# Future values summed on TensorE, two chunks in flight, and another engine for attention's turned sums

### What does this kernel compute?

```python
sm = softmax(full_attn)               # causal scores, and F=4 future ones
unpadded_future = sm[:, :, rows, cols_f]
future_x = einsum('bhtf,bhtfd->bhtd', unpadded_future, v_future)
causal_x = einsum('bhts,bhsd->bhtd', sm_causal, v)
new_x = (causal_x + future_x).transpose(0, 2, 1, 3).reshape(B, T, D)
return new_x @ W_proj.T
```

### Which lines change?

In `attention`, DVE in place of ACT copies the turned sums to ND, in one instruction per half in place of four; it does so among its reductions of the next group's maxima (the second half of group g-2 and the first half of group g-1). DVE also takes the next group's first two maxima before it negates the shift. `attention_output` has its 8 chunks written out without loops, with two buffers of VF, FP, PF, X1 and of a new tile OW. The exponentials are scaled by the reciprocal of the denominator before they weigh the values; ND's numerator times that reciprocal goes to OW. The sum over the four future positions and OW is formed by PE: where one transpose per batch stood, there are five matmuls against the identity that accumulate in PSUM. The feed-forward products of chunk i-1 are issued among the turning and projection of chunk i. The shift is one DVE instruction of 256 elements per chunk in place of four of 64. The result of the second feed-forward product lies in banks 0 and 1, and GELU of chunk i-1 and the copy of chunk i's turned rows alternate on ACT.

```diff
-            credit(dve, [top_done, shift_done, neg_done])
+            credit(dve, [top_done, shift_done, neg_done, nd_out])
+
+            def sums_kept(b, g, half):
+
+                if g < 0:
+                    b, g = b - 1, g + NG
+                dve.wait_ge(of_t, b * (2 * NG) + (2 * g + half + 2))
+                nd = c.ND[:, bass.ds(b * NC + HB * half, HB), GH * g:GH * g + GH, :]
+                src = c.PS[:, bank_of["sums", half], :].rearrange("p (n h r) -> p n h r", n=HB, h=GH)
+                nc.vector.tensor_copy(nd, src[:, :, :, 0:HS + 1]).then_inc(nd_out, 1)
...
-            def group(b, g, last_one):
-
-                reduce(b, g, range(2, NM))
+            def group(b, g, last_one, first_batch):
+
+                reduce(b, g, range(2, LEAD))
+                if g >= 2 or not first_batch:
+                    sums_kept(b, g - 2, 1)
+                reduce(b, g, range(LEAD, LEAD + 24))
+                if g >= 1 or not first_batch:
+                    sums_kept(b, g - 1, 0)
+                reduce(b, g, range(LEAD + 24, NM))
                 dve.wait_ge(max_taken, (b * NG + g + 1) * NM + 2)
...
                 dve.wait_ge(shift_t, done(b, NG, g))
                 dve.wait_ge(r2, before(b, NG, g))
                 nc.vector.tensor_scalar(c.SH[:, 0, :], c.PS[0:NC * GH, bank_of["shift", 0], 0:P], -1.0, None, ALU.mult
                                         ).then_inc(neg_done, 1)
 
-                if not last_one:
-                    reduce(b, g + 1, range(2))
-
             dve.wait_ge(max_taken, 2)
             reduce(0, 0, range(2))
-            with dve.Fori(0, B - 1) as b:
+            for g in range(NG):
+                group(0, g, False, True)
+            with dve.Fori(0, B - 2) as k:
                 for g in range(NG):
-                    group(b, g, False)
+                    group(k + 1, g, False, False)
             for g in range(NG):
-                group(B - 1, g, g == NG - 1)
+                group(B - 1, g, g == NG - 1, False)
+            sums_kept(B - 1, NG - 2, 1)
+            sums_kept(B - 1, NG - 1, 0)
+            sums_kept(B - 1, NG - 1, 1)
...
-            def sums_kept(b, g, half):
-
-                act.wait_ge(of_t, (b * NG + g) * 2 + half + 2)
-                nd = c.ND[:, bass.ds(b * NC + HB * half, HB), GH * g:GH * g + GH, :]
-                src = c.PS[:, bank_of["sums", half], :].rearrange("p (n h r) -> p n h r", n=HB, h=GH)
-                for h in range(GH):
-                    last = nc.scalar.copy(nd[:, :, h, :], src[:, :, h, 0:HS + 1])
-                last.then_inc(nd_out, 1)
 
             with act.Fori(0, B) as b:
...
             def shift(i):
...
+            def scale(i):
+                pf = c.PF[:, i % 2, :, :]
+                dve.wait_ge(s["exp"], i + 1)
+                if i:
+                    dve.wait_ge(s["scaled"], i)
+                    dve.wait_ge(s["o"], i)
+                nc.vector.tensor_reduce(c.DEN[:, :, :], pf.rearrange("p b (f h) -> p b h f", f=NF), X_AXIS, ALU.add
+                                        ).then_inc(s["den"], 1)
+                dve.wait_ge(s["den"], i + 1)
+                nc.vector.tensor_tensor(c.DEN[:, :, :], c.DEN[:, :, :], N5[:, :, i, :, HS], ALU.add
+                                        ).then_inc(s["den_both"], 1)
+                dve.wait_ge(s["den_both"], i + 1)
+                nc.vector.reciprocal(c.DEN[:, :, :], c.DEN[:, :, :]).then_inc(s["rec"], 1)
+                dve.wait_ge(s["rec"], i + 1)
+                nc.vector.tensor_tensor(pf.rearrange("p b (f h) -> p b f h", f=NF),
+                                        pf.rearrange("p b (f h) -> p b f h", f=NF),
+                                        bcast(c.DEN[:, :, :].unsqueeze(2), [P, B, NF, H1]), ALU.mult
+                                        ).then_inc(s["scaled"], 1)
+                if i >= 2:
+                    dve.wait_ge(s["o_t"], nth(i - 2, 1))
+                nc.vector.tensor_tensor(c.OW[:, i % 2, :, :].rearrange("p b (h d) -> p b h d", d=HS),
+                                        N5[:, :, i, :, 0:HS],
+                                        bcast(c.DEN[:, :, :].unsqueeze(3), [P, B, H1, HS]), ALU.mult
+                                        ).then_inc(s["o"], 1)
+
+            def weighed(i):
+                dve.wait_ge(s["scaled"], i + 1)
+                dve.wait_ge(vf_loaded[i % 2], stored(i // 2))
+                for b in (0, 1, 2):
+                    last = weigh(nc.vector, i, b)
+                    if b:
+                        last.then_inc(s["weighed"], 1)
...
+            for i in range(NC + 1):
+                if i + 1 < NC:
+                    scale(i + 1)
+                    weighed(i + 1)
+                if i < NC:
+                    first_residual(i)
+                    stats(i)
+                if i:
+                    second_residual(i - 1, 0)
+                if i < NC:
+                    apply(i, 0)
+                    apply(i, 1)
+                if i:
+                    second_residual(i - 1, 1)
+                if i + 2 < NC:
+                    shift(i + 2)
 
         @block.gpsimd
...
+                nc.scalar.activation(c.GE[:, h, :, :], c.PS[:, 4 + 2 * h:6 + 2 * h, :].rearrange(
+                    "p k (a n) -> p (k a) n", a=2), ACT.Gelu).then_inc(s["gelu"], 1)
+
+            exponent(0)
+            exponent(1)
+            for i in range(NC + 1):
+                for h in range(2):
+                    if i < NC:
+                        output(i, h)
+                    if i:
+                        gelu(i - 1, h)
+                if i < NC:
...
+            def turn(i, h):
+                pe.wait_ge(s["weighed"], nth(i, h))
+                if h == 1:
+                    pe.wait_ge(s["weighed_pool"], i + 1)
+                pe.wait_ge(s["o"], i + 1)
+                if i:
+                    pe.wait_ge(s["o_out"], nth(i - 1, h))
+                if i >= 2:
+                    pe.wait_ge(s["y"], nth(i - 2, h))
+                for n, b in enumerate(HALF_BATCHES[h][2]):
+                    parts = [c.OW[:, i % 2, b, :]] + [c.FP[:, i % 2, b, f, :] for f in range(NF)]
+                    for f, part in enumerate(parts):
+                        last = nc.tensor.matmul(c.PS[:, h, n * P:(n + 1) * P], part, c.IDENT[:, :],
+                                                start=(f == 0), stop=(f + 1 == len(parts)))
+                last.then_inc(s["o_t"], 1)
...
+                last.then_inc(s["down"], 1)
+
+            pe.wait_ge(s["loaded"], 16 * len(loads))
+            for i in range(NC + 1):
+                if i < NC:
+                    turn(i, 0)
+                if i:
+                    up(i - 1, 0)
+                if i < NC:
+                    turn(i, 1)
+                    project(i, 0)
+                if i:
+                    up(i - 1, 1)
+                if i < NC:
+                    project(i, 1)
+                if i:
+                    down(i - 1, 0)
+                    down(i - 1, 1)
+                if i < NC:
+                    turn_normal(i, 0)
+                    turn_normal(i, 1)
...
                     c.WP, c.W1, c.W2 = t.sb("WP", [P, D]), t.sb("W1", [P, F1]), t.sb("W2", [P, NB1, D])
-                    c.H, c.VF, c.FP = (t.sb("H2", [P, B, D]), t.sb("VF2", [P, B, NF * D]),
-                                       t.sb("FP2", [P, B, NF, D]))
-                    c.PF, c.DEN, c.X1 = (t.sb("PF", [P, B, NF * H1]), t.sb("DEN2", [P, B, H1]),
-                                         t.sb("X1", [P, B, D]))
+                    c.H, c.VF, c.FP = (t.sb("H2", [P, B, D]), t.sb("VF2", [P, 2, B, NF * D]),
+                                       t.sb("FP2", [P, 2, B, NF, D]))
+                    c.PF, c.DEN, c.X1 = (t.sb("PF", [P, 2, B, NF * H1]), t.sb("DEN2", [P, B, H1]),
```

More of the change, by code:

```diff
@@ L1424, in attention_output @@
 def attention_output(nc, m, c, dram, scratch):
[L1427 to L1435, removed]
+    names = ("loaded", "vf_even", "vf_odd", "h_loaded", "less", "exp", "den", "den_both", "rec", "scaled", "o", "weighed",
+             "weighed_pool", "o_t", "o_out", "proj", "x1", "stats", "moments", "var_eps", "rstd", "normed",
+             "turned", "z_ready", "up", "gelu", "down", "y", "gated", "res")
+    s = {n: m.sem("ao_" + n) for n in names}
+    nth = lambda i, h: 2 * i + h + 1
+    vf_loaded = (s["vf_even"], s["vf_odd"])
     X4 = c.X[:, :, :].rearrange("p (b n) d -> p b n d", b=B)
@@ L1457, in _ @@
         def _(sp):
[L1458 to L1466, removed]
+            for i in range(NC):
+                if i >= 2:
+                    sp.wait_ge(s["weighed"], nth(i - 2, 1))
+                    sp.wait_ge(s["weighed_pool"], i - 1)
+                sp.dma_start(c.VF[:, i % 2, :, :], scratch.vf[:, i, :, :].rearrange("b p n -> p b n")
+                             ).then_inc(vf_loaded[i % 2], 16)
+                if i:
+                    sp.wait_ge(s["x1"], nth(i - 1, 1))
```

(206 more changed lines are left out.)

63 lines of the change are left out of this document (20 added, 43 removed).

### Where does the old version spend its time?

The page is one execution under the profiler, slowest core; times in us unless marked ns, Lnnn a source line. Parts: engine busy times, 40 slices in busy tenths (PEclk is TensorE's granted clock), DMA queues, the critical chain, the costliest instruction groups (busy, mean ns, idle before and its releaser), DMA issues. The chain is left out here.

```text
span 1810.3 us, 36724 instructions
## 1 busy us (share of the span) xinstructions
PE 1463.5 (81%) x12848; PEld 869.6 (48%) x12848; DVE 1166.5 (64%) x2742; ACT 716.1 (40%) x1073; POOL 429.5 (24%) x733
## 2 busy tenths in 40 slices
PE   4876999999999477489989989979955666398797
PEld 3443566666666233223333333333314553297597
DVE  3897455555554588587767767767708984565467
ACT  2221222222221243546556556656653332514414
POOL 1454000000000233411322322222222332516401
PEclk8898899999999788869999989999977786699899
DMA  4100000000000133331111121120012213611203
GB/s 124 28 0 1 1 0 0 0 0 0 0 0 1 55 108 119 111 56 20 25 33 19 21 37 19 19 37 2 2 44 81 83 39 100 143 50 50 48 4 49
DMA packets 91956, 69.29 MB, mean 38 GB/s; under 512 B 50081, under 2 KB 72481, under 8 KB 91553
## 3 DMA queue, kind: packets, MB, share of 16 engines
q1 hardware_dynamic: 90992, 66.75, 15.1%
q10 hardware_dynamic: 816, 0.59, 0.1%
HBM read 43.79 MB, written 23.13 MB: 37 GB/s over the span
## 5 line engine op out<-in xcount | busy, mean ns | idle before, releaser
L1142 DVE TENSOR_REDUCE MP<-PS 128x1 f32<-128x512 f32 (+3 forms) x768 | 383.5, 550 | 144.1 <-PE PS L1286 93.0
L1259 ACT ACTIVATE PT<-PS 128x1024 f32<-128x1024 f32 (+3 forms) x384 | 291.6, 812 | 166.7 <-PE PS L1332 166.2
L1282 PE MATMUL PS<-KS,QS 96*128 96x512 bf16 (+3 forms) x768 | 241.0, 348 | 46.8 <-DMA KS<-qk_parts 22.6
L1332 PE MATMUL PS<-QS,KS 99*128 99x512 bf16 (+3 forms) x768 | 192.0, 334 | 20.5 <-ACT PT L1259 10.1
L1215 POOL TENSOR_SCALAR_AFFINE_SELECT PT<-PT 128x256 f32<-128x256 f32 x256 | 102.1, 407 | 401.1 <-ACT PT L1259 399.3
L680 DVE TENSOR_TENSOR HH<-PS,SG 128x1024 f32<-128x1024 f32 x72 | 88.2, 1224 | 146.5 <-PE PS L774 135.6
L1282 PEld LDWEIGHTS PS<-KS,QS 96*128 96x128 bf16 x768 | 72.1, 99 | 226.6 <-DVE MP L1142 121.7
L728 ACT ACTIVATE SG<-PS 128x1024 f32<-128x1024 f32 x72 | 72.9, 1023 | 254.8 <-PE PS L768 254.7
L1309 PE MATMUL PS<-PT,VG 128*32 128x512 f32 (+3 forms) x1536 | 166.5, 506 | 5.6 <-POOL PT L1215 4.9
L757 PEld LDWEIGHTS PS<-WD,HH 128*128 128x128 f32 x1152 | 138.7, 192 | 30.6 <-issue 30.6
L774 PE MATMUL PS<-HT,WU 128*128 128x512 f32 x288 | 137.3, 599 | 10.7 <-DVE HH L680 10.7
(11 more groups left out here) (277 smaller groups left out, 2439.7 us busy)
## 6 DMA issues: line engine op xcount, KB each, us to landing
future_v<-VF SPq DMA_DIRECT2D x8, 1024.0 KB, 4.4
VF<-future_v SPq DMA_DIRECT2D x8, 1024.0 KB
qk_parts<-PARTS SPq DMA_DIRECT2D x24, 256.0 KB, 2.6
QS<-qk_parts SPq DMA_DIRECT2D x96, 64.0 KB
KS<-qk_parts SPq DMA_DIRECT2D x96, 64.0 KB
XR<-ht_mid SPq DMA_DIRECT2D x8, 512.0 KB, 19.5
h<-H SPq DMA_DIRECT2D x8, 256.0 KB, 2.4
H<-h SPq DMA_DIRECT2D x8, 256.0 KB
```

The costliest lines, as they stand in the source:

```text
L1142: nc.vector.reduce_max(c.MP[:, t, half, h:h + 1], c.PS[:, max_bank(u), 0:w], X_AXIS).then_inc(max_taken, 1)
L1259: nc.scalar.activation(c.PT[:, u % 2, p, :, 0:w], c.PS[:, 2 * p:2 * p + 2, 0:w], ACT.Exp).then_inc(exp_done, 1)
L1282: last = nc.tensor.matmul(c.PS[:, bank, 0:w], c.QS[0:KM, slot, h, t * P:(t + 1) * P], c.KS[0:KM, slot, h, 512 * half:512 * half + w], star ...
L1332: mm = nc.tensor.matmul(c.PS[:, h, 0:w], c.KS[0:KA, g, h, s * P:(s + 1) * P], c.QS[0:KA, g, h, first:first + w], start=True, stop=True)
```

### What were the times without the change?

| | us | share of span |
|---|---|---|
| PE | 1463.5 | 81% |
| PEld | 869.6 | 48% |
| DVE | 1166.5 | 64% |
| ACT | 716.1 | 40% |
| POOL | 429.5 | 24% |

### What did the forecast say?

The stage behind attention was taken as bound by DVE, and by PE after the change. Savings of 20 (seven periods), 4 (first and last chunk) and 4 us (attention) gave 1814 - 28 = 1786 us, 8 times in 10 between 1767 and 1803.

### What happened to the run time?

Faster: a run takes 3.3% less time than it did.

The changed kernel took 1753.78 us (median of 4 runs, 1748.74 to 1759.81) against 1815.41 us (1810.04 to 1818.56) before, a ratio of 0.9665 with a 95% interval of 0.9626 to 0.9704. It is faster by 61.6 us, about twice the forecast.

The account below looks back on a forecast made before the run.

Parts of the forecast that it names:

- 4 us of gain net: In attention: DVE takes ACT's copies of ND, for which PE waits 9.8 us, but gains 32 copies; 4 us saved.
- DVE bounds the stage behind attention: Stage behind attention before the change: DVE busy 45.59 of 50 us, PE 32.19; period of a chunk 17.4 us.
- The estimate of 10 to 11 us of DVE per chunk: Stage behind attention: DVE loses 4.1 us of sums per chunk and joins small operations, leaving 10 to 11 us.
- PE takes over, period of a chunk 14.5 us: Stage behind attention after the change: PE becomes the limit, 13.9 us of work per chunk, 14.5 us with gaps.
- 13.9 estimated: PE's work per chunk behind attention: identity matmuls 4.7, second product 3.7, projection 0.9, first product 3.7, turning about 0.8 us.
- the faster pace: First product behind attention: 16 passes of 0.234 us, 3.7 us per chunk, in place of 5.5 at the low clock.
- its term of 24 us for the stage: Stage behind attention: seven periods save 7 x 2.9 = 20 us, the shorter first and last chunk some 4 us.
- The rival, a clock that stays low and a period of 20 us: Behind attention PE's clock stays low, period about 20 us; DVE's copies delay attention's maxima; 1832 us; slower by over 0.5%: 0.06.

### Why was the prediction wrong?

Faster was right, and the stage behind attention came out nearly as worked out; the term for attention was mis-sized by more than a factor of seven, 4 us against 29.9, and it alone put the time, 1753.8 us against 1786 us (1767 to 1803), outside the range.

- **Main cause of the outcome.** Two stages share the 59.0 us between the two traces: attention gave 29.9 us, the stage behind it 25.9 us, all else 3.2 us. In attention the cause is that ACT no longer copies the turned sums: with that alone the kernel took 1788.3 us against 1815.4, 27.1 us less. Behind attention it is PE's sum over the future positions together with a second chunk in flight (and the joined small operations that came with it): with the sum back on DVE the changed kernel took 1772.6 us, 18.9 us more, and with PE's sum alone in the old order the old kernel took 1824.8 us against 1816.4.
- **The step that failed: "4 us of gain net" in attention.** The prediction took PE's idle time for the copies, 9.8 us, as all that could be gained, and took off about 6 us for 32 more instructions on DVE. Four things were wrong in it. First, the copies on ACT went with a stall that no copy's wait shows: at the last turn of ACT's loop over batches ACT stood still for 6.0 us and PE idled 7.1 us for its exponentials; with the copy alone on DVE PE idled 1.0 us there. The cause of the stall stays open. Second, PE's own pace: with the copy alone on DVE, PE was busy 481.4 us in attention in place of 489.8 for the same instructions, at a granted clock of 0.99 in place of 0.97; in the changed kernel, at 0.97, it was 485.7. Third, DVE's first two maxima of the next group now come before the negation of the shift; this is part of the change, and the prediction gave it no price. PE had waited 10.2 us for DVE's maxima, in 16 waits, one per group, and 1.8 us after; that reordering alone took 7.1 us off (1808.3 us). Fourth, DVE's copies cost nothing that shows: they are 32 x 0.30 = 9.5 us of work on an engine that was idle 541.8 - 368.3 = 173.5 us of attention, and PE's wait for DVE's maxima did not grow with them (10.2 us before, 9.1 with the copy alone on DVE). In all, PE's idle time in attention fell from 52.0 to 26.2 us, and those 25.8 us are the three waits: 9.8 for the copies, 7.6 for exponentials, 8.4 for maxima.
- **DVE bounds the stage behind attention: right.** It was busy 91% of a window of 50 us before, and when the sum was put back on it the period of a chunk went from 14.28 to 18.13 us (with PE's granted clock down to 0.78 as well, which that run does not separate). The estimate of 10 to 11 us of DVE per chunk came out as 10.2.
- **PE takes over, period of a chunk 14.5 us: right, 14.28 measured.** PE was busy 65.26 us in five periods, 13.05 per chunk, against 13.9 estimated. The granted clock was 0.76 in a window of 50 us before, with PE busy 64% of it, and 1.00 over 50 us of the same stage after, with PE busy 90%, and the first feed-forward product fell from 5.5 to 3.8 us per chunk with no change in its instructions. With the sum back on DVE the clock was 0.78 and that product took 5.2 us per chunk. The prediction had used the faster pace, and its term of 24 us for the stage (20 for the periods, 4 for the ends) measured 25.9. Its split was a little off: the period before, over four chunks, was 17.56 us and not the 17.4 it read from one, so seven periods give 7 x 3.28 = 23.0 us and the ends 2.9.
- **The rival, a clock that stays low and a period of 20 us: it did not come.** But a period of 19.45 us came when PE had the sum without the second chunk in flight, at 4.7 us for the sum; there the cause was mainly the order: at a granted clock of 0.85 the first product took 5.5 us per chunk, 1.8 more than at full clock, against a period 5.2 us longer than the changed kernel's. In that old order the turning, projection, norm and feed-forward products of one chunk wait for each other on PE.
- **Not seen in the prediction: the sum on PE and the second chunk in flight need each other.** The prediction credited the sum with taking work off DVE. Alone it does so, and the stage gets 10.7 us longer, since PE's chain through one chunk grows; the second chunk, with the joined small operations and the written-out code but without PE's sum, shortens the stage by 2.6 us, since DVE still has 14.6 us of work per chunk and idles 3.6.

### What carries over to other kernels?

A wait line says how long one engine sat for one releaser, not what its removal is worth. Here a wait of 9.8 us went with 27 us. A copy that frees a PSUM bank is worth trying on an engine that is free when the bank is full: taking it from behind ACT's exponentials gave 27 us, joining its four instructions into one and leaving it there gave 5.5. Read the longest single wait of a line too: 7.1 of PE's 10.1 us for exponentials were one stall, and its end was 6.1 us of the gain. Before moving work to the engine that becomes the limit, check the chain through one item as well as the sums per engine: the sum moved to PE lost 10.7 us in the stage until a second chunk filled its waits.

### What did the runs show of the hardware?

- The copy of 128x144 float32 out of PSUM took 282 ns on ACT and 298 ns on DVE; four copies of 128x36 on ACT took 188 to 253 ns each, but 0.48 us from first start to last end.
- More work on PE went with a higher granted clock: with 20 matmuls against the identity per chunk in place of 4, and nothing else moved but the sum itself, it was 1.00 in place of 0.78 over some chunks in mid-stage, and the same 128 records of the first product took 30.1 us in place of 41.7.
- DVE's and POOL's products of VF and PF, both with two inputs in SBUF, hold each other up. Started 0.43 us apart in the changed kernel, and so overlapping (these lines give minimum, median and maximum in ns), the one of POOL took 1455 ns or more, where before, done ahead of DVE's in most chunks, it took 1072:

```profile
L1451 DVE TENSOR_TENSOR FP<-VF,PF x24: 676/679/1568, 1321.7 to 1418.7; 128x512 f32<-128x512 f32 x24
L1451 POOL TENSOR_TENSOR FP<-VF,PF x8: 1455/1458/1621, 1321.7 to 1416.2; 128x512 f32<-128x512 f32 x8
```

  The median of DVE's stayed at 679 ns but its mean rose to 974: of the three in a chunk one waits. The Trainium skill, "SBUF — State Buffer", section Who interferes with whom, states that a DVE tensor_tensor with both inputs in SBUF contends with GpSimd's reads; the trace agrees, with 2.77 us for three of DVE's where three alone took 1.88 us. What this cost the kernel was not measured.
